# Three of four token groups take their transposed input from a second, host-turned copy of x, normalised on GpSimd

## The diff under test

Groups 1 to 3 (the second to the fourth) no longer normalise x in `ln` and turn it on TensorE. The host also hands over x_turned, with features on partitions. It is loaded into the first `weighted` buffer. VectorE still makes mean and rstd with tokens on partitions; these 128 x 8 numbers are stored to DRAM (`scales`), read back as one row and broadcast to all partitions of `ln`. GpSimd then multiplies and adds on the turned copy (`norm_turned`, four operations of 128 x 512 a group), ahead of its part of the scan. ScalarE copies xT_hi and VectorE subtracts xT_lo from this SBUF buffer instead of PSUM. In the first group the splits of r, k, v go behind GpSimd's scan_add(0). The clears of sorted_rows read their zeros from the other `weighted` buffer, and the scales' transfers and the store of `opposite` stand among them.

```diff
@@ -73,7 +73,7 @@
 FIRST_MATS = WHERE["expert0"]
 HIGH_BY = (7, 10, 16, 21, 26, FIRST_MATS, FIRST_MATS, FIRST_MATS)
 VECTOR_LOW = (0, 1)
-POOL_LOW = tuple(n for n in range(MATS) if n not in VECTOR_LOW)
+POOL_LOW = (*range(2, 23), 26, 27, 23, 24, 25, *range(28, MATS))
 FIRST_BETA = 3
 WARMUPS = 12
 SMALL = 2 * KC * E + 2 * SCANS + 1 + 3 * KC
...
@@ -193,13 +193,14 @@
                    for n in ("gate6", "gate7", "gate0")]
         fetched = [over(f"fetched{g}", *PAIRS_AT[g], D, TILES)[:, :].rearrange("p (t d) -> p t d", t=TILES)
                    for g in range(LAST + 1)]
+        scale_rows = ln[:, :, :].rearrange("q t d -> q (t d)").rearrange("q (p j t) -> q j t p", j=2, t=TILES)
         att = ln[:, :, :].rearrange("p (c b) t -> p c b t", c=KC)
         att_late = ln[:, :, :].rearrange("p (b c) t -> p c b t", c=KC)
         stats0 = sb("stats0", [P, TILES, 6])
         mv0 = sb("mv0", [P, TILES, 2])
-        rstd0 = sb("rstd0", [P, TILES])
-        shift0 = sb("shift0", [P, TILES])
+        scale0 = sb("scale0", [P, 2, TILES])
+        rstd0, shift0 = scale0[:, 0, :], scale0[:, 1, :]
         stats_h = sb("stats_h", [P, TILES, 6])
         mv_h = sb("mv_h", [P, TILES, 2])
         rstd_h = sb("rstd_h", [P, TILES])
@@ -237,6 +238,7 @@
         gates = small_in[:, 0:TILES * E].rearrange("p (t e) -> p t e", t=TILES)
         carrier = sb("carrier", [1, 1])
         weighted = [sb(f"weighted{j}", [P, TILES, D + 1]) for j in range(2)]
+        turned = weighted[0][:, :, 0:D].rearrange("q (k h) d -> q k h d", k=KC)
         G0, U0, G1, U1, D0, D1, M0, M1 = [
...
@@ -385,6 +392,9 @@
         def half_cols(h):
             return slice(h * TIME, (h + 1) * TIME)
+        def by_half(a):
+            return a.rearrange("p (h d) -> p h d", h=2)
+
         def per_batch(a):
             return a.rearrange("p (b t) -> p b t", b=GB)
@@ -463,12 +473,36 @@
             sp.dma_start(first_rows[:, 0, :], weights[0, FIRST_MATS:MATS, 0:D]).then_inc(first_rows_loaded, 16)
             sp.wait_ge(zero_made, 1)
-            for e in range(E + 1):
+
+            def clear(e):
                 empty = sorted_rows[e * REGION:min((e + 1) * REGION, E * REGION + P), :].rearrange("(n p) d -> p n d", p=P)
-                sp.dma_start(empty, weighted[0][:, 0:1, :].broadcast_to([P, empty.shape[1], D + 1])).then_inc(cleared, 16)
-
+                sp.dma_start(empty, weighted[1][:, 1:2, :].broadcast_to([P, empty.shape[1], D + 1])).then_inc(cleared, 16)
+
+            def spread_scales(g):
+
+                sp.wait_ge(x_shift_ready, g + 1)
+                sp.dma_start(scales[g - 1, :, :], scale0[:, :, :].rearrange("p j t -> p (j t)")).then_inc(scales_stored, 16)
+                sp.wait_ge(scales_stored, 16 * g)
+                sp.dma_start(ln[:, :, :].rearrange("q t d -> q (t d)"),
+                             scales[g - 1:g, :, :].rearrange("a p j -> a (p j)").partition_broadcast(P))\
+                    .then_inc(scales_spread, 16)
+
+            def load_turned(g):
+                sp.wait_ge(scattered, at(g - 1, 16 * 2 * TILES, 0))
+                source = x_turned[:, :, g * GT:(g + 1) * GT].rearrange("q k (h d) -> q k h d", h=2)
+                for k in range(KC):
+                    sp.dma_start(turned[:, k, :, :], source[:, k, :, :]).then_inc(turned_loaded, 16)
+
+            load_turned(1)
+            for e in range(2):
+                clear(e)
+            spread_scales(1)
+            for e in range(2, 6):
+                clear(e)
             sp.wait_ge(rows_turned, 1)
             sp.dma_start(opposite[:, :], first_rows[:, 1, :]).then_inc(opposite_stored, 16)
+            for e in range(6, E + 1):
+                clear(e)
             def store_part(g):
                 for t in range(TILES):
@@ -481,6 +515,7 @@
             sp.dma_start(w_raw[0:1, FIRST_MATS:MATS, 0:D], bias[:, :].unsqueeze(0)).then_inc(bias_placed, 16)
             for g in range(2):
+                load_turned(g + 2)
                 sp.wait_ge(att_lo_ready, at(g, KC, KC))
                 for half in range(2):
                     source = x[(g + 2) * GT + half * 2 * P:(g + 2) * GT + (half + 1) * 2 * P, :]
@@ -489,7 +524,7 @@
                 store_part(g)
                 for half in range(2):
                     load_x(sp, g + 2, half)
-
+                spread_scales(g + 2)
             sp.wait_ge(table_ready, 1)
             _, at_row = nc.values_load_multi_w_load_instructions(
@@ -551,8 +586,7 @@
                                     channel_multiplier=1).then_inc(const_made, 1)
             def add_beta(g):
-                pool.wait_ge(xn_ready, at(g, 2, 2))
-                pool.wait_ge(xn_act_ready, at(g, 2, 2))
+                pool.wait_ge(x_shift_ready, at(g, 1, 1))
                 for half in range(2):
                     pool.wait_ge(x_loaded[half], at(g, 16, 16))
                 for t in range(TILES):
@@ -566,6 +600,23 @@
                     nc.gpsimd.tensor_tensor(flat, w_raw[:, n, :],
                                             w_hi[:, n, :, :].rearrange("p k d -> p (k d)").bitcast(F32),
                                             ALU.subtract).then_inc(pool_low_ready, 1)
+
+            def norm_turned(g):
+                pool.wait_ge(scales_spread, 16 * g)
+                pool.wait_ge(turned_loaded, 16 * KC * g)
+
+                def by_tile(k):
+                    return turned[:, k, :, :].rearrange("q h (i p) -> q h i p", p=P)
+
+                def rows_of(j):
+                    return scale_rows[:, j, :, :].rearrange("q (h i) p -> q h i p", h=2)
+                for k in range(KC):
+                    nc.gpsimd.tensor_tensor(by_tile(k), by_tile(k), rows_of(0), ALU.mult)\
+                        .then_inc(turned_scaled, 1)
+                for k in range(KC):
+                    pool.wait_ge(turned_scaled, at(g - 1, KC, k + 1))
+                    nc.gpsimd.tensor_tensor(by_tile(k), by_tile(k), rows_of(1), ALU.add)\
+                        .then_inc(turned_normed, 1)
             pool.wait_ge(xn_act_ready, 2)
             split_low(2, 4)
@@ -585,8 +636,10 @@
                 ins = nc.gpsimd.tensor_tensor(rows[0][:, t, :], rows[0][:, t, :], beta[:, :], ALU.add)
             ins.then_inc(beta_added, 1)
             split_low(14, 17)
-            pool.wait_ge(xn_ready, at(1, 2, 2))
-            split_low(17, WHERE["o"])
+            pool.wait_ge(x_shift_ready, at(1, 1, 1))
+            split_low(17, WHERE["r"])
+            norm_turned(1)
+            split_low(WHERE["v"] + 1, WHERE["o"])
             nc.gpsimd.memset(sum_w[:, :], 1.0 / P).then_inc(sum_w_made, 1)
             pool.wait_ge(sum_w_made, 1)
             nc.gpsimd.affine_select(out=ahead, in_=ahead, compare_op=ALU.is_gt, fill=0.0, base=0, pattern=[[1, P]],
@@ -690,7 +743,11 @@
                     pool.wait_ge(down_ps, at(LAST, 2 * E, 4))
                     nc.gpsimd.iota(spare_row, pattern=[[P, 32]], base=0, channel_multiplier=1,
                                    allow_small_or_imprecise_dtypes=True).then_inc(ids_made, 1)
+                if 0 < g < LAST:
+                    norm_turned(g + 1)
                 scan_add(g)
+                if g == 0:
+                    split_low(WHERE["r"], WHERE["v"] + 1)
                 if 0 < g < LAST:
                     add_beta(g + 1)
                 if g == 0:
@@ -752,14 +809,14 @@
                         if k == KC - 1:
                             ins.then_inc(lora_ps, 1)
-            def transpose_x(g):
+            def transpose_x():
                 for k in range(KC):
                     for t in range(TILES):
                         if k == 0:
                             if t < 2:
-                                pe.wait_ge(xn_ready, at(g, 2, t + 1))
+                                pe.wait_ge(xn_ready, t + 1)
                             else:
-                                pe.wait_ge(xn_act_ready, at(g, 2, t - 1))
+                                pe.wait_ge(xn_act_ready, t - 1)
                         ins = nc.tensor.transpose(MT[k][:, t * P:(t + 1) * P], ln[:, t, k * P:(k + 1) * P],
                                                   ident[:, :])
                     ins.then_inc(xT_ps, 1)
...
@@ -1034,9 +1091,6 @@
                     if g == LAST and e == E - 1:
                         unit(2, owners)
                         unit(3, owners)
-                    if e == E - 1 and nxt is not None:
-                        pe.wait_ge(scan_normed, at(g, TILES, TILES))
-                        transpose_x(nxt)
                 down(g, E - 1)
                 if nxt is not None:
                     pe.wait_ge(silu_ready, at(g, 2 * E, 2 * E))
@@ -1115,9 +1169,14 @@
                 copy(w_raw[:, WHERE[LORA_NAMES[i]], :], LORA_PS[i][:, :]).then_inc(lora_held, 1)
             def x_high(g):
+                if g:
+                    act.wait_ge(gu_ps, at(g - 1, 4 * E, 4 * E))
                 for k in range(KC):
-                    act.wait_ge(xT_ps, at(g, KC, k + 1))
```

(40 more changed lines are left out.)

## The program it belongs to

```python
xn = layernorm(x)
# layer 0: a gated scan and eight dense experts (two with low-rank additions), mixed by routing weights
z = xn @ W.T
m = gated_scan(sigmoid(lam_logit), z)                  # K = 4 decays along time
attn = layernorm(z + sum_k(m * eta)) * gamma + beta
gate, up = xn @ Wg[e], xn @ Wu[e]                      # [256, 256] for each expert e
ffn = sum_e weights[e] * ((silu(gate) * up) @ Wd[e])
x = x + attn + ffn
# layer 1: a decayed cumulative sum, and the two best of eight experts for each token
yn = layernorm(x)
r, k, v = sigmoid(yn @ Wr.T), yn @ Wk.T, yn @ Wv.T
out = r * cumsum(k * v / scale) * scale
attn = groupnorm(out) @ Wo.T
x = x + attn + sum over the top two of softmax weight * (yn @ expert_w[e] + expert_b[e])
```

## The kernel as it stood

| | before |
|---|---|
| median of three runs | 425.63 us (425.57 to 425.64) |
| profiled execution: its span | 425.3 us |
| TensorE (PE) busy | 413.8 us, 97% |
| VectorE (DVE) busy | 344.0 us, 81% |
| ScalarE (ACT) busy | 182.6 us, 43% |
| GpSimd (POOL) busy | 168.9 us, 40% |
| DMA, all queues | 48.97 MB, 115 GB/s on average |
| chain that ended last, by engine | PE 81%, DVE 9%, DMA 4%, issue 2% |

### Profiler output for the unedited kernel

How to read it: one execution, slowest core, us unless ns; L and a number is a source line. 1 busy time by engine, 2 the same in 40 slices (tenths; PEclk the granted TensorE clock), 3 DMA queues, 4 the chain that set the end, 5 groups by cost and what they waited for, 6 DMA issues and landing times.

```text
span 425.3 us, 7364 instructions
## 1 busy us (share of the span) xinstructions
PE 413.8 (97%) x2456; PEld 360.6 (85%) x2456; DVE 344.0 (81%) x1073; ACT 182.6 (43%) x358; POOL 168.9 (40%) x196
## 2 busy tenths in 40 slices
PE   8999999999999999999999999999999999999992
PEld 6688888978889988878889989788889888999872
DVE  6799998898997678989966888899779666668785
ACT  4745454443263536342536143524462253524130
POOL 1556369642136102510154716010720064455662
PEclk9999999999999999999999999999999999999998
DMA  8992699970771220000021300000202933522278
GB/s 275 414 317 97 192 277 279 280 192 0 105 132 64 83 68 0 2 0 2 12 88 42 108 2 0 2 2 0 88 13 72 262 124 117 150 74 88 76 217 289
DMA packets 32453, 48.97 MB, mean 115 GB/s; under 512 B 2728, under 2 KB 26560, under 8 KB 31904
## 3 DMA queue, kind: packets, MB, share of 16 engines
q1 hardware_dynamic: 26128, 36.27, 28.0%
q0 software_dynamic: 5296, 11.42, 10.5%
q10 hardware_dynamic: 992, 0.81, 0.6%
HBM read 24.83 MB, written 23.66 MB: 114 GB/s over the span
## 4 chain that ended last, share of the span: by engine, by line
PE 81%; DVE 9%; DMA 4%; issue 2%; POOL 1%; ACT 1%; DVEq 0%; SPq 0%; POOLq 0%
PE D L740 25%; PE G L740 21%; PE U L740 21%; PE M L740 8%; DMA fetched<-returned 3%; PE D L771 1%; DVE mid_lo L1388 1%; PE M L890 1%; DVE mid L1511 1%; DVE rows L1525 1%; DVE carry_gain L1762 1%; PE M L865 1%; DMA rows<-x 1%; DVE gamma L1764 1%; PE M L763 1%
## 5 line engine op out<-in xcount | busy, mean ns | idle before, releaser
L740 PE MATMUL D<-w_hi,mid_hi 128*128 128x256 f32 x260 | 74.2, 285 | 0.2 <-DVE rows L1525 0.2
L740 PE MATMUL D<-w_hi,mid_lo 128*128 128x256 f32 x260 | 73.5, 283 | 0.0
L740 PE MATMUL D<-w_lo,mid_hi 128*128 128x256 f32 x260 | 73.5, 283 | 0.0
L1131 ACT ACTIVATE mid<-G 128x512 f32<-128x512 f32 x64 | 38.0, 596 | 69.7 <-PE G L740 44.3
L1511 DVE TENSOR_TENSOR mid<-mid,U 128x512 f32<-128x512 f32 x64 | 43.0, 684 | 22.7 <-PE U L740 10.2
L1525 DVE SCALAR_TENSOR_TENSOR rows<-D,weight,rows 128x256 f32<-128x256 f32 x128 | 54.0, 476 | 8.8 <-remote 6.3
L566 POOL TENSOR_TENSOR w_lo<-w_raw,w_hi 128x512 fp32r<-128x512 f32 x35 | 50.3, 1469 | 23.0 <-ACT w_hi L1098 12.2
L1098 ACT ACTIVATE mid_hi<-mid 128x512 fp32r<-128x512 f32 x64 | 39.9, 631 | 38.8 <-DVE mid L1511 37.0
L1388 DVE TENSOR_TENSOR mid_lo<-mid,mid_hi 128x512 fp32r<-128x512 f32 x64 | 49.4, 793 | 4.6 <-ACT mid_hi L1098 3.3
L740 PEld LDWEIGHTS D<-w_hi,mid_hi 128*128 128x128 f32 x260 | 49.7, 191 | 2.1 <-issue 1.3
L740 PE MATMUL G<-xT_hi,w_hi 128*128 128x512 f32 x126 | 50.2, 398 | 0.3 <-POOL w_lo L566 0.3
(11 more groups left out here) (360 smaller groups left out, 939.3 us busy)
## 6 DMA issues: line engine op xcount, KB each, us to landing
sorted_rows<-weighted SPq DMA_DIRECT2D x8, 1542.0 KB, 19.3
stage<-sorted_rows SPq DMA_DIRECT2D x31, 128.5 KB, 2.5
w_raw<-weights SPq DMA_DIRECT2D x2, 1280.0 KB, 14.9
w_raw<-weights SPq DMA_DIRECT2D x2, 1024.0 KB, 23.8
w_raw<-opposite POOLq DMA_DIRECT2D x2, 1024.0 KB
fetched<-returned SPq DMA_DIRECT2D x4, 512.0 KB, 7.2
rows<-x SPq DMA_DIRECT2D x7, 256.0 KB, 3.3
w_raw<-weights SPq DMA_DIRECT2D x2, 768.0 KB, 8.7
```

The source lines that it names most:

```text
L740: ins = nc.tensor.matmul(out_ap, a, b, start=(first and n == 0), stop=(last and n == 3 * len(pairs) - 1))
L1131: nc.scalar.activation(mid[:, c, :], GU[2 * c][:, :], ACT.Silu).then_inc(silu_ready, 1)
```

## On the chip

Change in run time: +4.0%.

The changed kernel takes 442.7 us (median of four runs, 441.4 to 443.1) against 425.6 us: 1.0397 times as long, 95% interval 1.0384 to 1.0409. The profiled execution of the changed kernel has a span of 441.2 us against 425.3.

A forecast was written before the change was run, and what follows sets the result against it. The prediction took TensorE, busy 97% of the span, to bound the kernel. It summed 425.6 + 2 x 2.3 + 0.5 = 430.7 us, shaded to 429.8 as some overlaps may miss, with a range of 425.0 to 434.0 us.

The forecast's parts named there:

- Direction: Whole kernel: slower by over 0.2%, given a chance of 0.68, against 0.17 for faster and 0.15 for within 0.2%.
- TensorE's gain from the missing transposes, at most 0.4 us a group: Groups 1 to 3: eight transposes, 0.87 us, leave TensorE's chain; at most 0.4 us reaches the end if VectorE stays unchanged.
- xT_lo, 1.6 us more a group: VectorE's subtraction for the low part of x: two SBUF operands beside GpSimd's splits take 2.91 us against 1.29 from PSUM.
- mid_lo, 1.1 us more in groups 2 and 3: Both mid_lo subtractions before groups 2 and 3: GpSimd's work runs over them, each up to 0.7 us longer, 1.1 in sum.
- The passes' place in time: GpSimd's four passes of 1.3 to 1.4 us: start about 6 us after x_shift_ready at 158, end near 170.
- 2.3 us a boundary forecast: Groups 2 and 3 as inputs: 1.6 + 1.1 - 0.4, about 2.3 us lost each.
- The first boundary, 0.5 us: Group 1's boundary: scan additions already overlap x_low, splits of r, k, v lie beside VectorE's normalisation; about 0.5 us lost.

## Looking back

### Why the prediction was right in its direction and wrong in its size

The prediction was 429.8 us, between 425.0 and 434.0; the changed kernel took 442.7 us, against 425.6 before. Three boundaries carry the loss, where the last experts of one group end and the next group begins. The prediction gave them 0.5, 2.3 and 2.3 us. In the profiles they cost 6.8, 4.8 and 5.1 us.

**The main cause.** The change puts GpSimd instructions beside VectorE's norms. While one of them runs, VectorE's next small operation waits: an operation on 128 x 4 numbers took 1.5 to 1.7 us beside the new passes (1.6 us each) and 0.65 us beside additions of 0.7 us, instead of 0.16. Four such waits lengthen the norm of the scan by 5.7 us in each of groups 1 and 2, and TensorE, which had no slack there, waits for what follows. With the passes cut to one column (x of the later groups then stays unnormalised), and everything else of the change kept, the kernel took 432.0 us instead of 442.7. So the passes are 10.7 of the 17.1 us: in the profiles 4.2 and 4.5 us at the second and third boundary, and 2.4 at the first, where they hold two large subtractions of mid_lo (the low part of an expert's activations) for 4.07 us together instead of 1.48 (2.43 in the kernel before, beside weight splits). The kernel before with nothing changed but the place of the splits of r, k and v, behind the scan's additions, took 428.5 us, so that move is 2.9 us. Another 3.5 us has no run of its own. In the profile of the run with one-column passes it is 0.6 us at each of the later boundaries and, beyond what the splits' place costs, 2.1 at the first, about 0.9 of them xT_lo (the low part of the next group's x) from SBUF (2.2 to 2.3 instead of 1.3 us beside GpSimd's additions) and 1.2 TensorE's lower clock behind a wait of 2.7 us, where six products took 2.16 us instead of 1.39.

This is the rule of the Trainium skill, SBUF — State Buffer, section "Who interferes with whom": a VectorE instruction with two SBUF inputs, or one in a 2-port mode, and a GpSimd instruction that reads SBUF wait for each other as whole instructions. The traces agree for small operations (0.46 us beside pieces of 0.5 us, 0.65 beside 0.7, 1.6 beside 1.6). They agree too where the rule says that nothing should happen: the statistics of the scan in the first group, which read PSUM, took 1.41 us for four beside GpSimd's work, and 1.42 in group 1 with GpSimd idle. They don't agree with a loser that waits for one instruction only: with the passes cut in quarters a single 128x512 subtraction took 7.9 us beside 128-column passes of about 0.52 us each and two splits of 1.3 us.

**Direction.** The prediction said slower, because VectorE would stand beside GpSimd, and not because of the transfers. That held: with all transfers kept and the passes cut to one column, the second and third boundary cost 0.6 us each.

**TensorE's gain from the missing transposes, at most 0.4 us a group.** This can't be read apart from the losses. The 0.6 us a boundary that stay without the passes are 0.3 us less than the 0.9 us by which xT_lo is longer in that run, so most of the 0.87 us of transposes did not reach the end, as the prediction had said, and a few tenths may have.

**xT_lo, 1.6 us more a group.** It was 1.0 us more (2.29 against 1.29). The mechanism was right: two SBUF inputs beside GpSimd. The size was taken from weight splits at another place.

**mid_lo, 1.1 us more in groups 2 and 3.** These are the subtractions ahead of the input of groups 2 and 3, and it did not happen there: the pair took 0.69 and 0.68 us. The norm of the scan was itself so late that the passes were over before mid_lo began. Only with the passes held back behind that norm did mid_lo grow, by 1.6 us, and the kernel then took 438.2 us. Of the 5.0 us that this won between the two profiles, 1.4 was luck with the clock at the first boundary, where that run changes nothing.

**The passes' place in time was right and was read for the wrong victim.** They were put at about 6 us behind the scales, ending 12 us behind them; they began 5.0 and ended 11.4 us behind, at 1.6 us a pass instead of the forecast 1.3 to 1.4. In the kernel before, the start of this stretch of VectorE holds the norm of the scan, about ten small operations in a chain. The prediction looked only for the large operations in it and put the small ones at nothing. This is the step that failed: 2.3 us a boundary forecast, 4.8 and 5.1 measured. The four small operations alone lost 5.7 us.

**The first boundary, 0.5 us.** It cost 6.8 us, and so is the larger half of the miss. The prediction named the splits beside VectorE's normalisation and gave them next to nothing, again a chain of small operations without a price; five of them took 0.65 to 0.78 us each. With the splits' place alone changed, the boundary cost 2.3 us. It left out the new passes in the first group altogether, and they are 2.4 us of it. It took xT_lo there as overlapped already, though from PSUM it had not waited (1.29 us beside the same additions) and from SBUF it did (2.28). And it left out the lower clock of TensorE. With the passes behind the scan's norm, y's transposes began at the same 97.7 us as in the changed kernel, but layer 1's product for r, behind them, began 1.4 us earlier, at the full clock.

### What to carry to other kernels

Before you put work on GpSimd, lay its new instructions over VectorE's timeline and count the VectorE operations under them that read SBUF, small ones first. Here each small one waited for a whole GpSimd instruction, so four operations of 0.16 us beside instructions of 1.6 us lost 5.7 us, more than a pair of large subtractions did (1.6 to 2.6 us). Moving an instruction of GpSimd by a few microseconds moves everything behind it too, and that may be what meets the chain. Cutting the GpSimd work into short pieces helped the small operations and held two large ones longer, so it must be measured.

### What was not expected of the hardware

- A chain of VectorE operations on four numbers a partition advanced by exactly one operation for each GpSimd instruction (four in 6.4 us of four passes), also where the VectorE operation was an int32 TENSOR_SCALAR with one input (0.66 us beside additions of 0.7 us).
- One large VectorE subtraction (0.69 us alone) took 7.9 us beside a run of short GpSimd instructions of 0.52 us and two splits, much longer than any one of them, and ended 0.5 us behind the last. Another took 4.5 us beside short passes and the scan's multiplications, and also ended 0.5 us behind them. Beside 512-column passes of 1.6 to 2.1 us two subtractions took 4.1 us together.
- Three of the changed kernel's five waits of TensorE of 2.0 to 2.9 us were followed by stretches at the lower clock: 2.45 us instead of 1.39 for six products behind 2.9 us, 4.28 instead of 2.87 for a down product behind 2.0 us, and products of 0.41 us instead of 0.28 behind 2.1 us. Two waits of 2.02 and 2.04 us were followed by the full clock. One and the same down product behind the same wait of 2.0 us took 3.1 us in the changed kernel and 4.6 with the passes behind the scan's norm, so here the length of the last wait alone does not tell which comes.
